# The end of the attention: per-head normalisation and Wo in quarters, the last head turned by a matmul

**Trace summary.** The page is one execution under the profiler, slowest core; times in us unless marked ns, Lnnn a source line. Parts: engine busy times, 40 slices in busy tenths (PEclk is TensorE's granted clock), DMA queues, the critical chain, the costliest instruction groups (busy, mean ns, idle before and its releaser), DMA issues.

```text
span 426.3 us, 7917 instructions
## 1 busy us (share of the span) xinstructions
PE 395.2 (93%) x2694; PEld 277.4 (65%) x2705; DVE 323.5 (76%) x547; ACT 273.6 (64%) x462; POOL 114.6 (27%) x82
## 2 busy tenths in 40 slices
PE   8999998999999899999898999999999999968997
PEld 2669322222222249989687987878988788945775
DVE  1667787888882238987969788797878969998992
ACT  1231687787778406787696676867767787869512
POOL 1600100000000000016447273462834548431000
PEclk9999999999999989999999999999999999999999
DMA  8713599854500002785675757856577573540000
GB/s 289 311 32 57 113 377 328 308 166 140 144 2 1 2 0 72 284 350 198 221 285 211 276 198 240 308 209 244 195 295 287 197 247 151 196 198 0 2 0 25
DMA packets 12156, 76.27 MB, mean 179 GB/s; under 512 B 3832, under 2 KB 5240, under 8 KB 7144
## 3 DMA queue, kind: packets, MB, share of 16 engines
q1 hardware_dynamic: 12136, 76.01, 50.3%
HBM read 71.70 MB, written 0.36 MB: 169 GB/s over the span
## 4 chain that ended last, share of the span: by engine, by line
PE 40%; DVE 27%; issue 12%; ACT 10%; POOL 4%; DMA 3%; SPq 2%; DVEq 1%; ACTq 0%; POOLq 0%
DVE arena_b L787 9%; PE ps L1055 6%; PE ps L1316 6%; PE ps L1185 5%; PE ps L1021 5%; DVE arena_b L827 4%; PE ps L1044 4%; POOL arena_b L438 4%; PE ps L1009 3%; PE ps L976 2%; DVE arena_b L824 2%; ACT L589 2%; DMA arena_a<-in_ctx 2%; DVE arena_b L869 2%; DVE arena_b L895 2%
## 5 line engine op out<-in xcount | busy, mean ns | idle before, releaser
L707 DVE TENSOR_REDUCE small<-ps 128x1 f32<-128x1024 f32 x64 | 76.6, 1221 | 18.6 <-PE ps L1021 16.8
L515 ACT ACTIVATE arena_a<-ps 128x512 f32<-128x512 f32 x128 | 68.6, 601 | 16.8 <-PE ps L1044 15.9
L1185 PE MATMUL ps<-xT,wg 128*128 128x128 f32 x576 | 67.1, 275 | 0.0
L1185 PEld LDWEIGHTS ps<-xT,wg 128*128 128x128 f32 x576 | 65.7, 192 | 0.0
L444 POOL TENSOR_TENSOR wo_low<-wo,wo_high 128x1024 fp32r<-128x1024 f32 x21 | 55.9, 2678 | 30.4 <-ACT wo_high L565 30.4
L1185 PE MATMUL ps<-xT,wx 128*128 128x128 f32 x512 | 59.2, 276 | 0.0
L1185 PEld LDWEIGHTS ps<-xT,wx 128*128 128x128 f32 x512 | 57.8, 192 | 1.2 <-issue 1.2
L787 DVE SCALAR_TENSOR_TENSOR arena_b<-arena_b,cpar 128x128 f32<-128x128 f32 x168 | 46.1, 346 | 0.0
L1044 PE MATMUL ps<-arena_b 98*128 98x512 bf16 x128 | 41.1, 382 | 2.6 <-ACT arena_b L497 0.7
L1044 PEld LDWEIGHTS ps<-arena_b 98*128 98x128 bf16 x128 | 11.9, 96 | 43.8 <-ACT arena_a L515 30.2
L1021 PE MATMUL ps<-arena_b 96*128 96x512 bf16 x128 | 38.1, 380 | 1.3 <-DMA arena_b<-arena_b 1.2
(11 more groups left out here) (159 smaller groups left out, 636.7 us busy)
## 6 DMA issues: line engine op xcount, KB each, us to landing
wx<-in_wx SPq DMA_DIRECT2D x8, 2048.0 KB, 7.9
wg<-in_wg SPq DMA_DIRECT2D x8, 2048.0 KB, 7.8
wo<-in_wout SPq DMA_DIRECT2D x8, 2048.0 KB, 7.7
we<-in_we SPq DMA_DIRECT2D x8, 1024.0 KB, 10.1
arena_a<-in_ctx SPq DMA_DIRECT2D x3, 1024.0 KB, 12.3
arena_b<-arena_b SPq DMA_DIRECT2D x42, 64.0 KB, 2.4
wg<-in_wbc SPq DMA_DIRECT2D x1, 2048.0 KB, 10.3
wo<-in_wbc SPq DMA_DIRECT2D x1, 2048.0 KB, 8.6
```

What stands on the lines that cost most here:

```text
L515: act.activation(pb[:, b % 8], ps[:, score_bank(s, b), :], ACT.Exp, scale=SCALE).then_inc(probs, 1)
L707: dve.tensor_reduce(mx[:, c:c + 1], ps[:, 2 * (c % 2):2 * (c % 2) + 2, :], AX.XY, ALU.max).then_inc(row_maxed, 1)
L1185: last = pe.matmul(ps[:, banks + b // HB, P * (b % HB):P * (b % HB) + P], w[:, b, k], xT[:, k], start=k == 0, stop=k == KC - 1)
```

**Timings so far.**

| | before |
|---|---|
| time, median of 3 runs | 430.71 us (426.34 to 431.4) |
| profiled execution: its time / its span | 428.09 us / 426.3 us |
| TensorE matmul busy | 395.2 us (93%) |
| VectorE busy | 323.5 us (76%) |
| ScalarE busy | 273.6 us (64%) |
| GpSimd busy | 114.6 us (27%) |
| chain that ended last, by engine | PE 40%, DVE 27%, issue 12%, ACT 10%, POOL 4%, DMA 3% |
| mean granted TensorE clock | 0.996 |

**Reference program.**

```python
q = (query @ Wq).reshape(b, sq, 32, 16).transpose(0, 2, 1, 3)     # 32 heads, 8 key/value heads
...
probs = jax.nn.softmax(scores, axis=-1)
out = jnp.einsum('bhqk,bhkd->bhqd', probs, v)
out = out.transpose(0, 2, 1, 3).reshape(b, sq, 512)
return out @ Wo
...
x = x + xattn(layernorm(x), ctx_4096, ctx_4096, Wq, Wk, Wv, Wo)
x = x + mamba2(layernorm(x), ...)
x = x + moe(layernorm(x), ...)
```

**Modification.** The end of the attention is divided differently.

- `combine` for the second four heads adds only the first three of them; VectorE copies 96 partitions of it right after the copy of the first four heads, and `by_token` turns 96 rows of it, before the last quarter of the score blocks.
- Those three heads are normalised and turned to features ahead of the last product.
- The last head is not combined and turned in two steps: in `last_by_token` four matmuls have its saved partial sums as the stationary operand and the constant as the moving one, which sums and turns at once, into bank 3.
- `project_attention` takes one quarter of Wo at a time. The first stands between the last score blocks (`filler`), the second after the last product, the others after the sum of the last head.
- The normalised rows of the second layer norm are turned into two banks, and VectorE and ScalarE copy one half each to `xT`. Two `keep_warm` calls have one matmul less each and use bank 4.

```diff
@@ -232,7 +232,8 @@
         warm_set = sem("warm_set")
         stored = sem("stored")
         const_set, ident_set = sem("const_set"), sem("ident_set")
-        ln_step, rstd_ready, xt_psum, xt_copied = map(sem, ["ln_step", "rstd_ready", "xt_psum", "xt_copied"])
+        ln_step, rstd_ready, xt_psum, xt_copied, xt_half = map(
+            sem, ["ln_step", "rstd_ready", "xt_psum", "xt_copied", "xt_half"])
         qk_psum, part1, residual, part2, part3 = map(sem, ["qk_psum", "part1", "residual", "part2", "part3"])
         v_psum, v_copied, vslot_ready = map(sem, ["v_psum", "v_copied", "vslot_ready"])
         row_scores, row_maxed, m_step, m_rows, m_copied = map(
@@ -523,6 +524,9 @@
             save_pv(KVH - 1)
 
 
+            act.wait_ge(xt_psum, 2)
+            act.activation(xT[:, 2:4], ps[:, 5, 0:2 * P].rearrange("p (k n) -> p k n", k=2),
+                           ACT.Copy).then_inc(xt_half, 1)
             act.wait_ge(dt_step, 2)
             act.activation(ez, nz, ACT.Exp).then_inc(dt_act, 1)
             act.wait_ge(dt_step, 3)
@@ -721,29 +725,41 @@
                 maxima(i)
 
 
-            for f in range(2):
-                dve.wait_ge(combined, f + 1)
-                dve.tensor_copy(csb[:, f], ps[:, (0, 3)[f], :]).then_inc(comb_copied, 1)
-                dve.wait_ge(otr, f + 1)
-                by_head = ps[:, 2, :].rearrange("p (r j c) -> p r j c", r=REP, j=4)
-                dve.reciprocal(rden[:, 16 * f:16 * f + 16].rearrange("p (n o) -> p n o", o=1),
-                               ps[:, 2, :].rearrange("p (n c) -> p n c", c=32)[:, :, HD:HD + 1]
-                               ).then_inc(onorm, 1)
-                dve.wait_ge(onorm, 2 * f + 1)
-                dve.tensor_tensor(
-                    otok[:, 256 * f:256 * f + 256].rearrange("p (j r c) -> p r j c", j=4, r=REP),
-                    by_head[:, :, :, 0:HD],
-                    rden[:, 16 * f:16 * f + 16].rearrange("p (r j) -> p r j", r=REP).unsqueeze(3)
-                    .to_broadcast([P, REP, 4, HD]), ALU.mult).then_inc(onorm, 1)
-                dve.wait_ge(ot_psum, f + 1)
-                dve.tensor_copy(xT[:, 2 * f:2 * f + 2], ps[:, 0, 256 * f:256 * f + 256].rearrange(
-                    "p (k n) -> p k n", k=2)).then_inc(ot_copied, 1)
+            def normalize(out, by_head, inverse, denominator, n):
+
+                dve.wait_ge(otr, n + 1)
+                dve.reciprocal(inverse, denominator).then_inc(onorm, 1)
+                dve.wait_ge(onorm, 2 * n + 1)
+                dve.tensor_tensor(out, by_head, inverse.to_broadcast(list(by_head.shape)), ALU.mult).then_inc(onorm, 1)
+
+            def take_features(n, ks):
+                dve.wait_ge(ot_psum, n + 1)
+                dve.tensor_copy(xT[:, ks], ps[:, 0, P * ks.start:P * ks.stop].rearrange(
+                    "p (k n) -> p k n", n=P)).then_inc(ot_copied, 1)
+
+            dve.wait_ge(combined, 1)
+            dve.tensor_copy(csb[:, 0], ps[:, 0, :]).then_inc(comb_copied, 1)
+            dve.wait_ge(combined, 2)
+            dve.tensor_copy(csb[0:96, 1], ps[0:96, 3, :]).then_inc(comb_copied, 1)
+            tokens = ps[:, 2, :].rearrange("p (r j c) -> p r j c", r=REP, j=4)
+            by_kv = [otok[:, 256 * f:256 * f + 256].rearrange("p (j r c) -> p r j c", j=4, r=REP) for f in range(2)]
+            rden0 = rden[:, 0:16].rearrange("p (r j o) -> p r j o", r=REP, o=1)
+            rden1 = rden[:, 16:28].rearrange("p (r j o) -> p r j o", r=REP, o=1)
+            normalize(by_kv[0], tokens[:, :, :, 0:HD], rden0, tokens[:, :, :, HD:HD + 1], 0)
+            take_features(0, slice(0, 2))
+            normalize(by_kv[1][:, :, 0:3], tokens[:, :, 0:3, 0:HD], rden1, tokens[:, :, 0:3, HD:HD + 1], 1)
+            take_features(1, slice(2, 3))
+            last_head = ps[:, 3, 0:P].rearrange("p (r c) -> p r c", r=REP)
+            normalize(otok[:, 448:512].rearrange("p (r c) -> p r c", r=REP), last_head[:, :, 0:HD],
+                      rden[:, 28:32].unsqueeze(2), last_head[:, :, HD:HD + 1], 2)
+            take_features(2, slice(3, 4))
             dve.wait_ge(attn_psum, 1)
             dve.tensor_tensor(res[:], ps[:, 1, :], res[:], ALU.add).then_inc(attn_added, 1)
             dve.wait_ge(attn_added, 1)
             layer_norm(1)
             dve.memset(pre[:, :, 0:TAPS - 1], 0.0)
-            take_transposed(1, 6)
+            dve.wait_ge(xt_psum, 2)
+            dve.tensor_copy(xT[:, 0:2], ps[:, 6, 0:2 * P].rearrange("p (k n) -> p k n", k=2)).then_inc(xt_copied, 1)
 
 
             def step(n):
@@ -962,9 +978,12 @@
                 for _ in range(n):
                     pe.matmul(ps[:, bank, :], identb[:], csr[:, 0:512], start=True, stop=True)
 
-            def transpose_xn(n, src, bank):
+            def transpose_xn(n, src, bank, half=None):
                 for k in range(KC):
-                    last = pe.transpose(ps[:, bank, P * k:P * k + P], src[:, P * k:P * k + P], ident)
+                    at = P * k
+                    if half is not None and k >= 2:
+                        bank, at = half, P * (k - 2)
+                    last = pe.transpose(ps[:, bank, at:at + P], src[:, P * k:P * k + P], ident)
                 last.then_inc(xt_psum, 1)
 
             def project_k(t, ks=range(KC)):
@@ -1056,7 +1075,7 @@
                                      start=grp == 0, stop=grp == 3, tile_position=(0, 32 * j))
                 last.then_inc(pv_groups, 1)
 
-            def quarter(i, s, grp, turns=None, ahead=True, maxima=True):
+            def quarter(i, s, grp, turns=None, ahead=True, maxima=True, filler=None):
 
 
                 n, c = (i + 1, 2 * grp + 2) if grp < 3 else (i + 2, 0)
@@ -1072,6 +1091,8 @@
                     product(i, s, grp - 1)
                 elif grp == 0 and not first:
                     product(i - 1, (s + 2) % SLOTS, 3)
+                if filler is not None:
+                    filler(0)
                 columns(i, s, 4 * grp + 2, first)
                 if ahead and grp < 3:
                     rows(n, slot, c + 1)
@@ -1123,28 +1144,35 @@
                 for j in js:
                     last = pe.matmul(ps[32 * j:32 * j + 32, (0, 3)[f], :], comb, pvs[:, 4 * f + j],
                                      start=True, stop=True, tile_position=(0, 32 * j))
-                if js[-1] == 3:
-                    last.then_inc(combined, 1)
-
-            def by_token(f):
+                last.then_inc(combined, 1)
+
+            def by_token(f, n):
                 pe.wait_ge(comb_copied, f + 1)
                 if f:
                     pe.wait_ge(onorm, 2)
                 for r in range(REP):
-                    last = pe.transpose(ps[:, 2, P * r:P * r + P], csb[:, f, P * r:P * r + P], ident)
+                    last = pe.transpose(ps[:, 2, P * r:P * r + n], csb[0:n, f, P * r:P * r + P], ident[0:n, 0:n])
                 last.then_inc(otr, 1)
 
-            def by_feature(f):
-                pe.wait_ge(onorm, 2 * f + 2)
-                for k in (2 * f, 2 * f + 1):
+            def last_by_token():
+
+                pe.wait_ge(pv_saved, KVH)
+                for r in range(REP):
+                    last = pe.matmul(ps[:, 3, 32 * r:32 * r + 32], pvs[:, KVH - 1, P * r:P * r + P], comb,
+                                     start=True, stop=True)
+                last.then_inc(otr, 1)
+
+            def by_feature(n, ks):
+                pe.wait_ge(onorm, 2 * n + 2)
+                for k in ks:
                     last = pe.transpose(ps[:, 0, P * k:P * k + P], otok[:, P * k:P * k + P], ident)
                 last.then_inc(ot_psum, 1)
 
-            def project_attention(f):
-                pe.wait_ge(ot_copied, f + 1)
-                for k in (2 * f, 2 * f + 1):
-                    last = pe.matmul(ps[:, 1, :], xT[:, k], woa[:, k], start=k == 0, stop=k == KC - 1)
-                if f:
+            def project_attention(k):
+                if k != 1:
+                    pe.wait_ge(ot_copied, max(1, k))
+                last = pe.matmul(ps[:, 1, :], xT[:, k], woa[:, k], start=k == 0, stop=k == KC - 1)
+                if k == KC - 1:
                     last.then_inc(attn_psum, 1)
 
 
@@ -1154,25 +1182,28 @@
             combine(0, (0, 1, 2, 3))
             quarter(i, s, 1, ahead=False)
             combine(1, (0, 1, 2))
-            by_token(0)
+            by_token(0, P)
             quarter(i, s, 2, ahead=False)
-            by_feature(0)
-            quarter(i, s, 3, ahead=False, maxima=False)
+            by_feature(0, (0, 1))
+            by_token(1, 96)
+            pe.wait_ge(ld_woa, 16)
+            quarter(i, s, 3, ahead=False, maxima=False, filler=project_attention)
+            by_feature(1, (2,))
             product(i, s, 3)
-            pe.wait_ge(ld_woa, 16)
-            project_attention(0)
-            combine(1, (3,))
-            by_token(1)
-            by_feature(1)
             project_attention(1)
+            last_by_token()
+            project_attention(2)
+            by_feature(2, (3,))
```

(8 more changed lines are left out.)

**Estimate beforehand.** The attention's end was taken as one serial path through TensorE and VectorE, not throughput-bound. Removing 5.9 us, less 0.85 and 0.6, about 4 with the delay, plus 0.25, gives 4.4 of 430.7: 426.2 us, range 422 to 429.

**Outcome.** Faster: a run takes 1.0% less time than it did.

| | before | after |
|---|---|---|
| time, median of 20 runs each | 428.56 us (425.36 to 433.19) | 424.50 us (422.22 to 432.26) |
| ratio after / before | | 0.9896, 95% interval 0.9873 to 0.9919 |
| profiled execution: time / span | 428.09 / 426.3 us | 423.76 / 422.0 us |
| TensorE matmul busy | 395.2 us | 393.0 us |
| VectorE / ScalarE busy | 323.5 / 273.6 us | 323.2 / 274.0 us |

The kernel is 1.04% faster by the ratio, which is 4.5 us of 428.56; the medians in the table are 4.06 us apart. The ratio leaves out executions in a slow state, more than 1.5% above the fastest of their kernel (three of the twenty of the changed kernel); the table has them all. The busy times hardly changed: the gain is in waits and in order.

A forecast was written before the change was run, and what follows sets the result against it.

The forecast's parts named there:

- the place is one serial path: End of the attention: not throughput-bound, one serial path through TensorE and VectorE; TensorE waits 3.20 us, busy for only 1.10.
- summing and turning the last head in one step costs about 0.85 us: Last head: four products with a 32-column operand put on the path, about 0.85 us by the short passes (1.10 for seven).
- The turn and the copy of one block: Before `project_attention(3)`, which waits for them: a turn of one block and a copy of 128 columns add about 0.6 us.
- the work inserted before the last exponentials costs about 0.5 us net: Between the last score products: most of 1.8 us inserted TensorE work delays exponentials, a quarter of Wo comes off later.
- 1.71 us of the second half of Wo is clock: Second half of Wo: 3.62 us at granted clock 0.54, against 1.91 for the same passes at 2.4 GHz; 1.71 removed.
- half the copy of `xT` gives 0.25 us, capped by three warming matmuls: After the residual add: splitting the 0.69 us copy of `xT` between two engines gives 0.25 us more, capped by warming matmuls.
- the gain carries to the end: From the projections on: TensorE starts them that much earlier, their weights long landed, so 4.4 us of 430.7 reaches the end.
- The way to the other side: Inserted work starves ScalarE and small-column products drop the clock for Wo and the following norm: 432 us; slower given 0.01.

**Why the prediction was right.**

The main cause of the measured gain is a shorter chain at the end of the attention. From a landmark that both kernels have in the last head (the product of its second four score blocks) to the residual add it takes 10.55 us where it took 15.26. Of these 4.71 us, 1.62 are a clock that fell in the profile before and not in the one after, and about 3.1 are the chain itself. Executions at an equal clock agree: at a mean granted clock of 1.000 the changed kernel takes 423.63 us on average and the old one 426.75, at 0.996 they take 424.74 and 427.85, 3.1 us less both times (by comparison, the old kernel's means at 1.000 lie between 426.11 and 427.30). The whole kernel went from 428.56 to 424.50 us (medians), ratio 0.9896 (0.9873 to 0.9919). The forecast was a gain of 4.4 us; the ratio makes it 4.5, the medians 4.06. The forecast named 426.2 us because it started from 430.71, the median of the first three runs, where twenty runs gave 428.56.

That the total came so near is partly luck. The work that was put ahead of the last exponentials came out about 0.9 us better than forecast, and in the profile the last group gave 0.9 us back; neither was foreseen.

**That the place is one serial path: held.** While the old kernel waited through copy, turn, normalise, turn and copy, TensorE was busy for 1.10 of 3.20 us. Moving the first half of Wo into these waits, with no instruction added and the old route kept, brought the add 2.63 us nearer to the last exponentials in the trace; with the clock's 1.62 taken off, 1.0 of it is order alone. The measured time does not show it (ratio 0.9996, 0.9959 to 1.0034; 1.0 us would be 0.998).

**That summing and turning the last head in one step costs about 0.85 us: held, though the working does not give it.** It took 0.81. The forecast priced it by seven passes in 1.10 us, 0.16 each; that makes 0.63 for four passes and 1.26 for the eight that the trace of the changed kernel has, so 0.85 was a guess between the two. The turn and the copy of one block, put at 0.6 together, took 0.50 (147.65 to 148.15). With the last head alone put back on the old route (sum, copy, turn), the add came 1.47 us later: the sum of 0.98 and the turn of 0.45 replace 0.81, 0.42 of VectorE's work comes out from under a quarter of Wo, and 0.43 is hand-overs and longer matmuls. Of the parts of the chain itself that the runs measured apart this is the largest.

**That the work inserted before the last exponentials costs about 0.5 us net: this term had the wrong sign.** The forecast let most of 1.8 us of inserted work show up as delay and took a quarter of Wo off again. The last product did end 0.56 us later (144.84 against 144.40, with the landmark 0.12 earlier). But about 1.5 us of turns and Wo had been inserted, so some 0.9 us of it fell into time that TensorE had spent waiting for ScalarE. With the quarter of Wo put back behind the last product the add came 0.40 us later, and with the three other heads' turns put back there, 0.24 later. Early was a gain of some tenths instead of a cost of 0.5, which is enough for the add to gain 4.7 where about 4 was forecast. That the other heads are done early is not the heart of the change: without it the add was only those 0.24 us later, and 0.7% of the 1.04% stayed in the time (ratio 0.993, 0.9885 to 0.9974).

The parts so measured, 1.62 of clock, 1.0 of order, 1.47, 0.40 and 0.24, add up to 4.7. Each was taken by itself, some out of the old kernel and some out of the changed one, so the sum fits but proves nothing.

**That 1.71 us of the second half of Wo is clock: held for the profile, too large for the median.** With matmuls that compute nothing in the waits of the old kernel, that half took 2.00 us instead of 3.62, at a granted clock of 1.00 instead of 0.54. In all six profiles in which these waits were filled, wholly or for the most part, there was no such fall; in both of the old kernel there was. But the time did not move (ratio 1.000, 0.9956 to 1.0045; 1.62 us would be 0.996, just inside), and part of the reason is that the fall comes in some executions only: of 47 executions of the old kernel, 15 had a mean granted clock of 1.000. Another part is that half of the gain was lost further on in the profile with these matmuls: 1.74 us at the projections, 0.8 at the end. At the start of the projections the changed kernel is 4.98 us ahead; less 1.62 of clock that is 3.36, near the 3.1 us by which it is faster at an equal clock. How much of the rest is clock stays open: the mean granted clock is 0.9979 against 0.9952 over the executions that the ratios count, but 0.9956 against 0.9946 over all of them, the longest included. So it is not shown that the changed kernel's clock falls less often. The variant of the old kernel with Wo in the waits had no fall in its profile either, and a mean clock no better than the old kernel's (0.9950); where its other executions have their falls was not traced.

**That half the copy of `xT` gives 0.25 us, capped by three warming matmuls: held.** The stretch from the add to the projections went from 5.70 to 5.43 us; the copies ended at 153.52, the matmuls at 153.71. Before, the copy had ended at 158.62 and four warming matmuls at 158.76, so there too the matmuls came last: by the traces it is the matmul left out (0.86 us for four, 0.65 for three) that shortens the stretch, and the split copy only makes room for it. No run tried one without the other.

**That the gain carries to the end: held, but for the clock.** The projections and the groups behind them stayed 4.8 to 5.2 us earlier until the last group; there the clock fell in the profile of the changed kernel after a wait of 2.58 us, and 1.97 us of matmuls took 3.50, of which 0.88 us reached the end.

**The way to the other side**, that starved exponentials and short products would let the clock fall through Wo and the norm, did not come: the exponentials got one new gap of 0.23 us, and the clock stayed at 1.00 from the last product to the add.

**What to carry to other kernels.**

Where a tail passes one small result to and fro between engines, look at what else the waiting engine still has to do, cut it into pieces of the length of the waits, and let a matmul do two steps (sum and turn) where it can. Before adding up what a slow clock costs, find out in how many executions it is slow: one profile shows one execution, and here a third of the executions of the old kernel (15 of 47) had a mean clock of 1.000. A part that a trace shows at 1 or 2 us can be lost in a time that spreads by 5; measure it from a landmark to a landmark.

**What the runs showed of the hardware.**

Whether the clock falls after a given wait is not fixed by the kernel's program. In the last group TensorE waits 2.53 to 2.60 us for VectorE in all eight profiles, after the same work; the 32 matmuls behind it took 1.97 us in six of them, and 3.50 and 3.52 in two (the changed kernel, and that with the first quarter of Wo put back behind the last product). In the last half of Wo the kernel before had 3.62 us once and 3.05 once, the fall to 1.2 GHz coming a little later against the work. The Trainium skill, "TensorE: Matmul & The Clock Gate", Part 1, says of a kernel's start that the number of matmuls that run at the lower clock varies from run to run of one kernel; these traces show such a variation in the middle of one (3.62 and 3.05 us).

A float32 product is paid for in passes: a quarter of Wo (one matmul, 512 columns) took 0.94 us at the full clock, where a bf16 matmul of 512 columns took 0.22 (three in 0.65). The Trainium skill, "FP8 and Floating Point Precision", TensorE Precision Notes, states four passes for true float32, and 0.94 over 0.22 agrees. With 32 columns the four float32 products of the last head took 0.81 us, not a sixteenth of four times 0.94, which is 0.24: these short products did not shrink in proportion to their columns. The trace has eight weight loads of 0.19 us each beside them; that these set the 0.81 is not shown.
